# Node-array DMA issues on a second queue, inverse counts in the edge weights, and indices copied a step early, in a three-pass graph network kernel

### Which function is being tuned?

```python
def spline_conv(x, src, dst, u, W, root, bias):
    h = jnp.einsum('nd,kdo->kno', x, W)
    msg = (1.0 - u)[:, None] * h[0][src] + u[:, None] * h[1][src]
    agg = segment_sum(msg, dst, n) / jnp.maximum(cnt, 1.0)[:, None]
    return agg + x @ root + bias
# L0: x1 = spline_conv(x, W1...); x2 = spline_conv(x1, W2...); y = layernorm(x + x2)
# L1: h = relu(concat[y[row], edge_attr] @ W1a + b1a) @ W1b + b1b
#     agg = segment mean of h by col
#     out = layernorm(y + relu(concat[y, agg, u[batch]] @ W2a + b2a) @ W2b + b2b)
```

### What does the change do?

Three things. In pass one the two node stores, and in pass two the node load and the node store, are issued by ScalarE at the end of its step instead of by SyncE. In passes one and two the edge weights u and 1-u are multiplied by the edge's inverse count in the setup, so that the one-hot is plain: four VectorE operations with a compare and a multiply become one compare over 128x512. Pass three keeps the weighted one-hot. The copy of the gather's indices runs one step ahead of the gather, in all three passes, with eight buffers for four. (A fourth piece, in the path that is not taken here, adapts it to the new weights.)

```diff
+                inv_by_tile = bank[6][:, 0:V * G].rearrange("p (v g) -> p v g", v=V)
+                for mean, plain in ((u_mean, u_all), (omu_mean, omu_all)):
+                    dve.tensor_tensor(mean[:, :, :].rearrange("p g v -> p v g"), plain[:, :, :].rearrange("p g v -> p v g"),
+                                      inv_by_tile, ALU.mult)
...
                     gather_rows(pool, g, top, self.table, self.s_idx, self.s_got, self.s_go)
+                fetch_sources(pool, g.back(-1), self.s_idx, self.s_T)
...
+        def fetch_sources(pool, g, s_idx, s_T):
+            if g.real():
+                if g.follows(8):
+                    pool.wait_ge(s_T, g.back(8).done(1))
+                pool.tensor_copy(src_now[:, g.slot(8), :], at_group(src_all, g)).then_inc(s_idx, 1)
+
         def gather_rows(pool, g, top, table, s_idx, s_got, s_go):
-            pool.tensor_copy(src_now[:, g.slot(4), :], at_group(src_all, g)).then_inc(s_idx, 1)
             pool.wait_ge(s_idx, g.done(1))
...
         def make_onehot(dve, n, iota, s_oh, s_ag):
+
+            if n.follows(2):
+                dve.wait_ge(s_ag, n.back(2).done(1))
+            dve.tensor_tensor(onehot[:, n.slot(2), :, :], iota[:, :].unsqueeze(1).to_broadcast([P, U, P]),
+                              rel_all[:, bass.ds(n.number * U, U)].unsqueeze(2).to_broadcast([P, U, P]), ALU.is_equal).then_inc(s_oh, 1)
+
+        def make_weighted_onehot(dve, n, iota, s_oh, s_ag):
...
# pass one, sync
                             load_windows(sp, n.back(-2), messages[0], window1, s_win, s_ag, e.s_put if joined else None)
-                            store_nodes(sp, n.back(4), x1_tab, four_nodes, x1, s_x1, s_px1)
-                            store_nodes(sp, n.back(4), z_tab, four_nodes, z, s_z, s_pz)
-                        run_steps(sp, LAG, 4, step, edges, nodes)
+                        run_steps(sp, LAG, 0, step, edges, nodes)
...
# pass one, scalar
-                            e.first_part(act, g.back(2))
+                            e.first_part(act, g.back(2), omu_mean if joined else omu_all)
...
                                 act.activation(x1T[:, n1.slot(2), :], bank[4 + n1.slot(2)][:, :], ACT.Identity, bias=b1_col[:, :]).then_inc(s_x1T, 1)
-                        run_steps(act, LAG, 3, step, edges, nodes)
+                            store_nodes(act, n.back(4), x1_tab, four_nodes, x1, s_x1, s_px1)
+                            store_nodes(act, n.back(4), z_tab, four_nodes, z, s_z, s_pz)
+                        run_steps(act, LAG, 4, step, edges, nodes)
...
# pass two, sync
                             e.store(sp, g.back(3))
-                            load_nodes(sp, n.back(-3), z_tab, tile_nodes, s_x, (norm.s_v,))
                             load_windows(sp, n.back(-2), messages[1], window, s_win, s_ag, e.s_put if joined else None)
-                            store_nodes(sp, n.back(4), y_tab, tile_nodes, done, norm.s_y, s_put)
-                        run_steps(sp, LAG, 4, step, edges, nodes)
+                        run_steps(sp, LAG, 0, step, edges, nodes)
...
# pass two, scalar
                             norm.apply(act, n.back(3), s_put)
-                        run_steps(act, LAG, 3, step, edges, nodes)
+                            load_nodes(act, n.back(-3), z_tab, tile_nodes, s_x, (norm.s_v,))
+                            store_nodes(act, n.back(4), y_tab, tile_nodes, done, norm.s_y, s_put)
+                        run_steps(act, LAG, 4, step, edges, nodes)
...
# pass three, vector
-                                make_onehot(dve, n, node_iota_u, s_oh, s_ag)
+                                make_weighted_onehot(dve, n, node_iota_u, s_oh, s_ag)
```

More of the change, by code:

```diff
@@ L186, in build @@
         start_row = sb("start_row", [1, -(-NT // (U * WINDOW_GROUPS)) * U * WINDOW_GROUPS], I32)
-        src_all = sb("src_all", [P, G, V], I32)
+        src_all = sb("src_all", [P, G + 1, V], I32)
         u_all = sb("u_all", [P, G, V])
         omu_all = sb("omu_all", [P, G, V])
+        u_mean = sb("u_mean", [P, G, V])
+        omu_mean = sb("omu_mean", [P, G, V])
         ends_all = sb("ends_all", [P, G, V, 2])
@@ L220, in build @@
         u_col = sb("u_col", [P, 1])
-        src_now = sb("src_now", [P, 4, V], I32)
+        src_now = sb("src_now", [P, 8, V], I32)
         erows = sb("erows", [P, 4, V, D])
@@ L406, in _ @@
                 dve.memset(start_row[:, :], 0)
+                dve.memset(src_all[:, G:G + 1, :], 0)
                 dve.wait_ge(s_ld, 16 * LISTS)
@@ L446, in _ @@
                 dve.wait_ge(s_ll, 1)
-                dve.tensor_copy(src_all[:, :, :].rearrange("p g v -> p v g"), by_tile[:, 0, :, :])
+                dve.tensor_copy(src_all[:, 0:G, :].rearrange("p g v -> p v g"), by_tile[:, 0, :, :])
                 dve.wait_ge(s_dsm, 1)
@@ L522, in gather, with first_gathers @@
                     gather_rows(pool, g, top, self.table, self.s_idx, self.s_got, self.s_go)
+                fetch_sources(pool, g.back(-1), self.s_idx, self.s_T)
+            def first_gathers(self, pool, top):
+                fetch_sources(pool, Group(0, 0, G, EDGES, E), self.s_idx, self.s_T)
+                for n in range(2):
+                    self.gather(pool, Group(0, n, G, EDGES, E), top)
             def transposes(self, pe, g):
@@ L548, in copy_T, with first_part @@
                     act.activation(rowsT[:, g.slot(2), :], bank[0][:, 0:EDGES], ACT.Copy).then_inc(self.s_xT, 1)
-            def first_part(self, act, g):
+            def first_part(self, act, g, weights):
                 if g.real():
@@ L556, in first_part, with mixed @@
                         a = act.activation(part0[:, g.slot(2), v, :], bank[1 + g.slot(2)][:, v * 2 * D:v * 2 * D + D], ACT.Copy,
-                                           scale=at_group(omu_all, g)[:, v:v + 1])
+                                           scale=at_group(weights, g)[:, v:v + 1])
                     a.then_inc(self.s_t0, 1)
-            def mixed(self, dve, g):
+            def mixed(self, dve, g, weights):
                 if g.real():
@@ L569, in mixed @@
                                                      in0=bank[1 + g.slot(2)][:, v * 2 * D + D:(v + 1) * 2 * D],
-                                                     scalar=at_group(u_all, g)[:, v:v + 1], in1=part0[:, g.slot(2), v, :],
+                                                     scalar=at_group(weights, g)[:, v:v + 1], in1=part0[:, g.slot(2), v, :],
                                                      op0=ALU.mult, op1=ALU.add)
@@ L582, in gather_rows @@
                 pool.indirect_dma_start(erows[:, g.slot(4), v, :], None, table,
-                                        IndirectOffsetOnAxis(ap=src_now[:, g.slot(4), v:v + 1], axis=0),
+                                        IndirectOffsetOnAxis(ap=src_now[:, g.slot(8), v:v + 1], axis=0),
                                         bounds_check=top, oob_is_err=False).then_inc(s_got[g.slot(4)], 16)
@@ L727, in sum_messages @@
             counts = window1[:, 2, 1, 0:U]
+            shares = window1[:, 2, 2, 0:U]
             def node_group(number, first):
@@ L775, in _ @@
                         dve.wait_ge(s_sum, EDGE_TILES + 2)
-                        dve.reciprocal(window1[:, 1, :, INV], counts).then_inc(s_all, 1)
+                        dve.reciprocal(shares, counts).then_inc(s_sum, 1)
+                        dve.wait_ge(s_sum, EDGE_TILES + 3)
+                        for u in range(U):
+                            dve.tensor_scalar(window1[:, 1, u, 0:D], window1[:, 1, u, 0:D], shares[:, u:u + 1], None, ALU.mult)
+                        dve.memset(window1[:, 1, :, INV], 1.0).then_inc(s_all, 1)
                 for s in summing:
@@ L825, in step @@
                             load_windows(sp, n.back(-2), messages[0], window1, s_win, s_ag, e.s_put if joined else None)
-                            store_nodes(sp, n.back(4), x1_tab, four_nodes, x1, s_x1, s_px1)
-                            store_nodes(sp, n.back(4), z_tab, four_nodes, z, s_z, s_pz)
-                        run_steps(sp, LAG, 4, step, edges, nodes)
+                        run_steps(sp, LAG, 0, step, edges, nodes)
                         if edges:
                             all_stored(sp, e.s_put, 4)
-                        if nodes:
-                            all_stored(sp, s_px1, 4)
-                            all_stored(sp, s_pz, 4)
                     @block.gpsimd
@@ L846, in _ @@
                         if edges:
-                            e.gather(pool, Group(0, 0, G, EDGES, E), top)
-                            e.gather(pool, Group(0, 1, G, EDGES, E), top)
+                            e.first_gathers(pool, top)
                         run_steps(pool, LAG, 0, step, edges, nodes)
@@ L912, in step @@
                                 act.activation(x1T[:, n1.slot(2), :], bank[4 + n1.slot(2)][:, :], ACT.Identity, bias=b1_col[:, :]).then_inc(s_x1T, 1)
-                        run_steps(act, LAG, 3, step, edges, nodes)
```

(22 more changed lines are left out.)

### Where does the old version spend its time?

How to read it: one execution, slowest core, us unless ns; L and a number is a source line. 1 busy time by engine, 2 the same in 40 slices (tenths; PEclk the granted TensorE clock), 3 DMA queues, 4 the chain that set the end, 5 groups by cost and what they waited for, 6 DMA issues and landing times. The chain is left out here.

```text
span 1929.9 us, 45422 instructions
## 1 busy us (share of the span) xinstructions
PE 1621.6 (84%) x11022; PEld 1460.2 (76%) x11022; DVE 1206.2 (63%) x4467; ACT 1046.0 (54%) x2555; POOL 808.2 (42%) x1196
## 2 busy tenths in 40 slices
PE   2599899999966666666663999999999999999997
PEld 1399888888864555555453899999999999999986
DVE  4266555555643977887884466666666666666666
ACT  0255555555532755565653455656656565665655
POOL 0664444454306644554521644343433434344311
PEclk9999999999985988888885999999999999999999
DMA  1488888888864888888885644444444444444431
GB/s 45 117 254 266 253 262 259 263 267 257 265 221 136 250 227 233 233 235 233 234 229 150 172 118 145 134 140 136 135 141 129 143 135 138 134 135 140 132 117 61
DMA packets 422885, 350.79 MB, mean 182 GB/s; under 512 B 46740, under 2 KB 350550, under 8 KB 422774
## 3 DMA queue, kind: packets, MB, share of 16 engines
q1 hardware_dynamic: 400646, 309.49, 53.1%
q0 software_dynamic: 18816, 38.57, 8.1%
q10 hardware_dynamic: 3312, 1.51, 0.3%
HBM read 207.83 MB, written 141.56 MB: 181 GB/s over the span
## 5 line engine op out<-in xcount | busy, mean ns | idle before, releaser
L649 DVE TENSOR_SCALAR onehot<-node_iota_u,rel_all,inv_all 128x128 f32<-128x128 f32 x784 | 222.3, 348 | 163.2 <-POOL inv_all L845 159.1
L711 ACT ACTIVATE done<-val,nmr,rstd 128x128 f32<-128x128 f32 x784 | 321.8, 490 | 0.8 <-DMA y_tab<-done 0.6
L1089 POOL TENSOR_TENSOR node_in<-node_in,b2b_bc 128x512 f32<-128x512 f32 x98 | 126.4, 1290 | 405.4 <-PE bank L1114 405.4
L582 POOL DMA_INDIRECT erows<-in_x_dram,src_now x196 | 201.0, 1026 | 113.6 <-POOL src_now L578 78.6
L582 POOL DMA_INDIRECT erows<-y_tab,src_now x196 | 199.7, 1019 | 111.6 <-POOL src_now L578 79.9
L582 POOL DMA_INDIRECT erows<-x_tab,src_now x196 | 198.4, 1012 | 111.5 <-POOL src_now L578 78.7
L539 PE MATMUL bank<-w,rowsT 128*128 128x256 f32 x784 | 236.7, 431 | 0.0
L556 ACT ACTIVATE part<-bank,omu_all 128x128 f32<-128x128 f32 x392 | 122.7, 364 | 207.4 <-PE bank L539 207.1
L691 ACT ACTIVATE std<-mv,eps 128x4 f32<-128x4 f32 x196 | 58.1, 296 | 296.6 <-DVE mv L682 296.6
L568 DVE SCALAR_TENSOR_TENSOR mess<-bank,u_all,part 128x128 f32<-128x128 f32 x392 | 118.4, 343 | 110.9 <-ACT part L556 110.9
L675 DVE BATCH_NORM_STATS2 stats<-val 128x6 f32<-128x128 f32 x784 | 170.3, 280 | 3.4
(11 more groups left out here) (168 smaller groups left out, 4436.1 us busy)
## 6 DMA issues: line engine op xcount, KB each, us to landing
window<-messages SPq DMA_DIRECT2D x784, 64.0 KB
window<-messages SPq DMA_DIRECT2D x392, 65.0 KB
node_in<-in_x_dram SPq DMA_DIRECT2D x98, 256.0 KB
x_tab<-val SPq DMA_DIRECT2D x98, 256.0 KB, 2.9
z_tab<-done SPq DMA_DIRECT2D x98, 256.0 KB
node_in<-z_tab SPq DMA_DIRECT2D x98, 256.0 KB, 3.4
y_tab<-done SPq DMA_DIRECT2D x98, 256.0 KB
node_in<-y_tab SPq DMA_DIRECT2D x98, 256.0 KB
```

The source lines that it names most:

```text
L582: pool.indirect_dma_start(erows[:, g.slot(4), v, :], None, table, IndirectOffsetOnAxis(ap=src_now[:, g.slot(4), v:v + 1], axis=0), bounds_ ...
L649: d = dve.tensor_scalar(onehot[:, n.slot(2), t, :], iota[:, :], rel_all[:, bass.ds(n.number * U + t, 1)], inv_all[:, bass.ds(n.number * U ...
L711: a = act.activation(done[:, k, t, :], val[:, k, t, :], ACT.Identity, bias=nmr[:, k, t:t + 1], scale=rstd[:, k, t:t + 1])
L1089: pool.tensor_tensor(node_in[:, n.slot(8), :, :], node_in[:, n.slot(8), :, :], b2b_bc[:, :].unsqueeze(1).to_broadcast([P, U, D]), ALU.add) ...
```

### What were the times without the change?

| quantity | value |
|---|---|
| median of 3 runs | 1929.51 us (1925.2 to 1931.81) |
| the profiled execution's own time | 1931.77 us |
| its span in the trace | 1929.9 us |
| busy share: PE, DVE, ACT, POOL | 84%, 63%, 54%, 42% |
| DMA, whole span | 350.79 MB, mean 182 GB/s |

### Did it help?

The edit saved 6.3% of the run time.

The changed kernel takes 1807.63 us (median; 1801.23 to 1814.07) for 1929.4 us before: a ratio of 0.937, with a 95% interval of 0.932 to 0.942. That is 122 us less, where 63 were forecast; 1866 us was the forecast, 1832 its lower bound.

A forecast was written before the change was run, and what follows sets the result against it. SyncE's issuing of DMAs was taken to set the pace where the change acts; 43 us less in pass two and 20 us in pass one made 63 us less, 1866 us, with a range of 1832 to 1908.

The forecast's parts named there:

- SyncE sets the pace in passes one and two: Pass two: SyncE's queue takes 4.50 us a step, hardly ever idle; without the z load and y store, 3.4 us.
- ScalarE pays for the two issues: Pass two: ScalarE's 2.5 us a step plus about 1.15 us of issues, with short waits, gives 3.8 to 4.0 us.
- The transfers leave some 15% of room: Pass two: the transfers, at 223 GB/s and a share of 0.79, leave some 15% of room.
- TensorE caps pass one: Pass one: PE, busy 4.59 of 4.94 us a step, caps the gain at 34 us; 20 us taken.
- The plain one-hot takes 0.4 us a step off VectorE: Pass two: VectorE works 3.4 us a step and loses perhaps 0.4 us by the plain one-hot.
- Pass three stays: Pass three keeps its operations, and so its time.
- The strongest way to the other side: ScalarE's two issues, behind its waits, delay nodeT_hi and the mixing by 0.3 us over 196 steps: 1990 us; slower 0.06.

### Why the gain was right in its direction and half in its size

The prediction put the gain at 63 us: 43 in pass two, whose step it expected ScalarE to stop at 4.0 us, and 20 in pass one, which it expected TensorE to cap. Measured were 82.4 and 52.5 us between the first and the last step of these passes, in two traces that lie 130.5 us apart. What set the pace before was as predicted; the limits that were to take over after it were set too high.

The main cause of the gain is that SyncE issues fewer DMAs. Before, its issues and the register work beside them filled nearly all of the step, 4.86 us in pass one and 4.37 us in pass two: it waited for other engines for 11.2 and 4.0 us of the whole passes. With only the four node-array issues moved to ScalarE, and the rest of the kernel as before, the time fell from 1928.34 to 1816.99 us, 111 of the 122 us. With the other two parts of the change and no move, it was 1931.49 us, not faster. Adding one issue to SyncE's step in pass two, with the same bytes, made that pass 47.3 us longer; taking 18% of the bytes away, with the same issues, made it 6.5 us shorter, of which about 5 us is that the issue itself was shorter. In pass one neither was tried; there the cause rests on SyncE's queue and on the move alone, with which the pass took 419.7 us for 471.2, beside 467.5 us with the rest of the change and no move.

The Trainium skill, "DMA: Bandwidth & Descriptors", section "Issuing engines are not separate DMA queues", says that transfers started by different engines run on the same 16 DMA engines, and that issuing from several engines saves only the sequencer's time, "which is usually small relative to the DMA itself". That issue time is what is saved agrees with these runs: the traffic is the same, 350.79 and 350.77 MB. That it is small does not hold here: it was the pace of two passes.

Point by point:

- **SyncE sets the pace in passes one and two, and could run pass two at 3.4 us a step without two of its issues.** Right. Its slices filled only 69% of a 4.5 us step in pass two (3.10 us); the rest is put down to register work between them, and still the queue hardly waited. With two issues fewer and 18% fewer bytes its queue went at 3.26 us a step. The Trainium skill, "Perfetto Trace Analysis", section "What 'DMA-bound' means", describes an issuing engine that binds by a track that is solid with DMA slices; here it bound with gaps between them. The signs were that it waited for the message that it stores only four times in 98 steps, 2.7 us in all, and that its period was nearly the same from step to step, with one longer step in four.
- **ScalarE pays for the two issues: 2.5 us of work and 1.15 us of issues a step, so that pass two stops at 3.8 to 4.0 us.** Wrong, and the largest of the misses: pass two reached 3.52 us a step. The issues were added to ScalarE's work, but its queue issues DMAs while its activations run. In the timeline of ScalarE in the changed kernel the load of z (ACTq) begins during the copy `rowsT` and the store of y during the normalizing activations:

```profile
668.01 0.29 ACT L717 ACTIVATE std<-mv,eps 128x4 f32<-128x4 f32 x1
668.19 0.38 ACT L562 ACTIVATE rowsT<-bank 128x256 f32<-128x256 f32 x1
668.30 0.43 ACTq L652 DMA_DIRECT2D node_in<-z_tab  x1
668.46 0.50 ACT L737 ACTIVATE done<-val,nmr,rstd 128x128 f32<-128x128 f32 x1
668.83 0.46 ACTq L661 DMA_DIRECT2D y_tab<-done  x1
668.84 1.26 ACT L737 ACTIVATE done<-val,nmr,rstd 128x128 f32<-128x128 f32 x3
670.72 0.63 ACT L570 ACTIVATE part<-bank,omu_mean 128x128 f32<-128x128 f32 x2 [0.62 <-PE bank L553]
```

  The four activations on line 737 run from 668.46 to 670.10, 1.64 us, which is what the same four took before. The idle time that follows is a wait for TensorE. (ScalarE's busy time, 246.94 us for 246.32 before, shows nothing either way, as issues are not counted in it.) In program order the two issues stand behind the activations of their step, and yet the load of z begins at 668.30, before the first of the four. The Trainium skill, "Perfetto Trace Analysis", section "DVE / Act Engine Instruction", describes this: the sequencer pushes an engine instruction into a wait queue and is then free for the next; the rows agree.
- **The transfers leave some 15% of room.** Too little, and without a working: 223 GB/s at a share of 0.79, from which the prediction read it, is 282 GB/s at a share of 1, 27% more (an estimate). Between the first and the last step of the nodes it was 231 GB/s at 0.82, and the changed kernel moves 288 GB/s at 0.99, 25% more. That is where pass two now stands: with 18% fewer bytes its step falls from 3.52 to 3.35 us. There SyncE's queue, at 3.26 us a step and almost without waits, seems to hold it again; VectorE, busy for 301.41 of 326 us, is a rival that was not tried.
- **TensorE caps pass one: busy for 353.37 of 380 us, 4.59 us of each 4.94 us step, so that at most 34 us can go there, of which 20 were taken.** Wrong: the pass lost 52.5 us. In the same stretch the changed kernel runs 86 steps for 77, 4.42 us each, with TensorE (the first figure behind the length) busy for all of it:

```profile
120.00:500.00 380.00, 380.00 (x2829) 355.79 (x2829) 213.56 (x516) 227.77 (x510) 218.33 (x408) 1.00 0.95 296
```

  So its idle 0.35 us of a step went whole, and the cap, which took busy time as work that can't shrink, fell as well, from 4.59 to 4.42 us a step for the same matmuls at the same mean durations (274 and 275 ns for the one-hot's and the root's product in both). Matmuls overlap, and busy time counts an overlap once: before, 615 of 274 ns in the one-hot's product count as 81.0 us. That busy time shrank because the matmuls followed each other more closely is argued from this and was not tried. The Trainium skill, "Perfetto Trace Analysis", section "Identifying the Most-Contended Engine", warns that matmul busy time does not tell how near TensorE is to its limit; these numbers agree. What bounds pass one now, TensorE at 418.54 of 419 us or the transfers at a share of 0.94, was not tried.
- **The plain one-hot takes 0.4 us a step off VectorE.** Right: 343.73 to 300.77 us in pass two is 0.44 us a step. It gained nothing while SyncE set the pace: with it, and without the move, the kernel took 1931.49 us. After the move it could: with the move alone pass two stood at 3.72 us a step, VectorE busy for 339.11 of 360 us and SyncE waiting for VectorE's messages in 52 places. What it gained then is not shown clear of the noise.
- **The other two parts together.** They make 1816.99 into 1807.63 us, about 9 us, and the intervals of the two ratios (0.940 to 0.944, and 0.932 to 0.942) overlap. With the index copy back in the gather's own step and the rest of the change, the time was 1809.08 us, so nothing is shown for the early copy.
- **Pass three stays.** Right: 812.3 and 813.5 us.
- **The strongest way to the other side: ScalarE's two issues hold up its own copies by 0.3 us a step, 1990 us.** It did not come about: the issues ran beside its activations, as in the rows above.

### What carries over to other kernels?

Read the issuing engine's queue as an engine of its own: when it goes from step to step with one period and what it issues is ready before it gets there, count its issues, with the register work between them, before anything about bytes or compute. An issue that goes to an engine with long operations queued can be free there, so cost it by that engine's timeline and not by adding it to its busy time. A cap should come from work that is known to be needed: TensorE's busy time gave one that was too tight. The room that transfers have is worked out from their share, and not guessed: 0.79 left 27%, where 15% was put down.

### What did the runs show of the hardware that was not expected?

- One more direct DMA on SyncE's queue costs 0.48 us a step in the time, with the bytes unchanged; on the queue two loads take 1.00 us where one takes 0.41 us. The slice hardly depends on the bytes: 0.41 us for 256 KB and for each load of 128 KB, 0.35 us for 64 KB.
- DMA issues on ScalarE's queue (0.43 and 0.46 us in the rows above) run beside its activations; four of these took 1.64 us with and without them.
- Once a second hardware queue took part of the direct DMAs (104.30 MB for 1.51 MB in the whole kernel), the DMA engines went from 231 to 271 GB/s in pass two with the move alone, and to 288 GB/s, at a share of 0.99, with the whole change.
